# A transformer layer on one core: weights split in pieces behind the first queries, and the end of attention folded into the first feed-forward batch

**Profiler page.** How to read it: one execution, slowest core, us unless ns; L and a number is a source line. 1 busy time by engine, 2 the same in 40 slices (tenths; PEclk the granted TensorE clock), 3 DMA queues, 4 the chain that set the end, 5 groups by cost and what they waited for, 6 DMA issues and landing times.

```text
span 1253.0 us, 18846 instructions
## 1 busy us (share of the span) xinstructions
PE 1164.9 (93%) x5680; PEld 799.2 (64%) x5680; DVE 1007.6 (80%) x1366; ACT 700.9 (56%) x1601; POOL 661.0 (53%) x496
## 2 busy tenths in 40 slices
PE   5989999999999999999999999999767999999995
PEld 4755565566556556556565566566346888888885
DVE  3698989899899988989998898999644666777764
ACT  2466566566666656666575666666433455444551
POOL 1455565565656665566566565666314244444354
PEclk9999999999999999999999999999977999999998
DMA  6378787788978878887887888788861010111011
GB/s 264 71 186 190 172 199 184 187 200 200 207 183 197 196 184 198 202 205 190 197 199 182 194 203 202 181 195 197 207 180 51 18 51 33 50 50 43 24 34 34
DMA packets 108686, 192.35 MB, mean 154 GB/s; under 512 B 30056, under 2 KB 67312, under 8 KB 108016
## 3 DMA queue, kind: packets, MB, share of 16 engines
q1 hardware_dynamic: 107376, 187.80, 61.0%
q10 hardware_dynamic: 1280, 4.20, 1.4%
HBM read 44.06 MB, written 9.44 MB: 43 GB/s over the span
## 4 chain that ended last, share of the span: by engine, by line
PE 42%; SPq 26%; DVE 12%; DMA 6%; issue 6%; ACT 4%; POOL 2%; POOLq 0%; DVEq 0%; ACTq 0%
SPq L329 23%; PE u_bank L479 8%; DMA arena<-arena 5%; DVE arena L961 4%; PE s_bank L619 4%; PE s_bank L620 4%; PE s_bank L621 4%; PE s_bank L515 3%; PE q_bank L449 3%; DVE neg_max L1014 3%; PE s_bank L516 3%; PE s_bank L517 3%; PE z_bank L638 2%; PE z_bank L636 2%; PE z_bank L637 2%
## 5 line engine op out<-in xcount | busy, mean ns | idle before, releaser
L791 ACT ACTIVATE arena<-s_bank,neg_max 128x512 f32<-128x512 f32 x512 | 347.3, 684 | 201.9 <-DVE neg_max L1014 196.5
L1014 DVE TENSOR_REDUCE neg_max<-s_bank 128x2 f32<-128x1024 f32 x256 | 307.0, 1199 | 45.4 <-PE s_bank L517 44.1
L961 DVE STREAM_TRANSPOSE arena<-arena 128x1024 f32<-128x1024 f32 x256 | 315.5, 1232 | 5.5 <-DMA arena<-arena 5.3
L479 PE MATMUL u_bank<-arena,v_lat 128*64 128x512 f32 x1024 | 250.1, 610 | 25.2 <-DMA arena<-arena 25.0
L1236 POOL TENSOR_TENSOR q_lo<-roped,q_hi 128x512 fp32r<-128x512 f32 x128 | 167.5, 1308 | 194.5 <-ACT q_hi L741 194.5
L515 PE MATMUL s_bank<-k_split,q_hi 128*128 128x512 f32 x512 | 215.4, 421 | 7.6 <-POOL q_lo L1236 4.9
L517 PE MATMUL s_bank<-k_split,q_lo 128*128 128x512 f32 x512 | 201.7, 394 | 0.0
L516 PE MATMUL s_bank<-k_split,q_hi 128*128 128x512 f32 x512 | 201.3, 393 | 0.0
L1277 POOL TENSOR_TENSOR u_lo<-arena,u_hi 128x512 fp32r<-128x512 f32 x64 | 87.1, 1363 | 168.8 <-ACT u_hi L858 168.8
L479 PEld LDWEIGHTS u_bank<-arena,v_lat 128*64 128x64 f32 x1024 | 62.9, 137 | 147.8 <-issue 111.0
L515 PEld LDWEIGHTS s_bank<-k_split,q_hi 128*128 128x128 f32 x512 | 96.6, 189 | 77.6 <-POOL q_lo L1236 37.9
(11 more groups left out here) (148 smaller groups left out, 2108.8 us busy)
## 6 DMA issues: line engine op xcount, KB each, us to landing
arena<-arena SPq DMA_DIRECT2D x1024, 128.0 KB, 2.4
inv_b<-inv_scratch SPq DMA_DIRECT2D x128, 128.0 KB, 3.4
x_t<-in_xT SPq DMA_DIRECT2D x8, 512.0 KB, 5.7
x_b<-in_x SPq DMA_DIRECT2D x8, 512.0 KB, 6.0
k_split<-k_split ACTq DMA_DIRECT2D x16, 256.0 KB, 3.6
x_scratch<-z SPq DMA_DIRECT2D x8, 512.0 KB, 3.9
x_t<-x_scratch SPq DMA_DIRECT2D x8, 512.0 KB, 3.9
x_b<-x_scratch SPq DMA_DIRECT2D x8, 512.0 KB, 3.3
```

The costliest lines, as they stand in the source:

```text
L479: mm = pe.matmul(u_bank[64 * h:64 * h + 64, :], v_lat[:, kt], rhs, start=(kt == 0), stop=(kt == TT - 1))
L791: e = act.activation(probs[:, k % 2, m * SEQ:(m + 1) * SEQ], s_bank[k % 2][:, m], ACT.Exp, bias=neg_max[:, S.buf, j:j + 1], accum_out=sums ...
L961: dve.transpose(rows[:, k // 2, 8 * (k % 2):8 * (k % 2) + 8], probs[:, k % 2].rearrange("p (a g c) -> p a g c", a=8, g=4)).then_inc(turned ...
L1014: dve.tensor_reduce(neg_max[:, S.buf, 2 * k:2 * k + 2], s_bank[k % 2][:], AX.X, ALU.max, negate=True).then_inc(rowmax[k], 1)
```

**Old kernel.**

- median of three runs: 1251.37 us
- the profiled execution's own time: 1254.82 us
- its span in the trace: 1253.0 us
- PE busy: 1164.9 us, 93%
- DVE busy: 1007.6 us, 80%
- ACT busy: 700.9 us, 56%
- POOL busy: 661.0 us, 53%
- mean granted TensorE clock: 0.978

**Reference program.**

```python
# x: (8, 512, 256) float32; 16 heads, rank 64, nope 128, rope 64
q = (x @ wq_a_w + wq_a_b) @ wq_b_w + wq_b_b        # per head: q_nope 128, q_pe 64
ckv = x @ wkv_a_w + wkv_a_b                        # compressed_kv 64, k_pe 64
kv = compressed_kv @ wkv_b_w + wkv_b_b             # per head: kv_nope 128, v 128
q_pe, k_pe = rope(q_pe), rope(k_pe)                # one k_pe for all heads
scores = einsum('bqhd,bkhd->bhqk', [q_nope, q_pe], [kv_nope, k_pe]) / sqrt(128)
attn = einsum('bhqk,bkhd->bqhd', softmax(scores), v) @ wo_w + wo_b
x = layernorm(x + attn)
gate = x @ Wg + bg                                 # 8 experts, the 6 best chosen
w = softmax over the chosen, for the 6 routed experts
routed = sum_n w_n * ((silu(x @ Wgate_n + bgate_n) * (x @ Wup_n + bup_n)) @ Wdown_n + bdown_n)
share = silu(x @ Ws_up + bs_up) @ Ws_down + bs_down   # 2 shared units of 128
out = layernorm(x + routed + share)
```

**Modification.** In the opening, the first two heads' weights and the first pair's `wq_raw` are loaded by ScalarE's queue as small transfers, beside SyncE's, which now begins with `w_a` and `x_t`. Two of the 16 absorbing matmuls come ahead of the latents, the others between and behind the first queries; `wq_split` is made in three pieces (pair 0, pairs 1 to 3, pairs 4 to 7), the last two inside the pipeline.

At the other end, `w_in` is loaded at the start into a tile of its own and is split in the last attention step (ScalarE high, GpSimd low). The rows of batch 1 are loaded ahead of the last regrouping. The values of item 7 and the projections of items 6 and 7, the residual and its statistics, and the split of `w_out` now lie inside units 1 to 5 of the first feed-forward batch. That batch waits for `z_set` only ahead of its first `down_unit`, and turns its routing weights after unit 1. Its next batch's routing moves from unit 1 to unit 3. The `SLOT` table is rotated by one.

```diff
...
-        wq_raw = view(0, 3072).rearrange("p (a c m) -> p a c m", a=PAIRS, c=3)
-        wqn = view(3072, 2048).rearrange("p (h i) -> p h i", h=HEADS)
-        wkn = view(5120, 1024).rearrange("p (h j) -> p h j", h=HEADS)
+        wq_raw = view(10240, 3072).rearrange("p (a c m) -> p a c m", a=PAIRS, c=3)
+        wqn = view(2048, 2048).rearrange("p (h i) -> p h i", h=HEADS)
+        wkn = view(4096, 1024).rearrange("p (h j) -> p h j", h=HEADS)
...
-        raw_in = view(2048, DC * 2 * ROUTED * HID)
-        raw_sh = view(5120, DC * SHARED * HID)
-        raw_out = view(0, UNITS * DIM).rearrange("p (u n) -> p u n", u=UNITS)
-        half_pre = view(6144, 2 * SEQ).rearrange("p (m q) -> p m q", m=2)
-        tanh_pre = view(7168, 2 * SEQ).rearrange("p (m q) -> p m q", m=2)
-        hidden = view(8192, 2 * SEQ).rearrange("p (m q) -> p m q", m=2)
+        raw_in = sb("raw_in", [P, DC * 2 * ROUTED * HID])
+        raw_sh = rot
+        raw_out = view(2048, UNITS * DIM).rearrange("p (u n) -> p u n", u=UNITS)
...
-            for dst, src, loaded in ((wqn, t["wqn"], m_loaded), (wkn, t["wkn"], m_loaded), (b_qn[:], t["b_qn"], m_loaded),
-                          (wq_raw, t["wq_raw"], q_loaded), (b_q[:], t["b_q"], q_loaded),
-                          (w_a[:], t["w_a"], k_loaded), (x_t[:], t["xT"][:, :, 0:SEQ], xt_loaded),
-                          (b_a[:], t["b_a"], k_loaded), (rope[:], t["rope"], k_loaded),
-                          (ident[:], t["ident"], k_loaded),
-                          (wv, t["wv"], g_loaded), (wo, t["wo"], g_loaded), (b_v[:], t["b_v"], g_loaded),
-                          (b_o[:], t["b_o"].to_broadcast([P, DIM]), g_loaded),
-                          (x_b[:], t["x"][0], x_loaded)):
+            for dst, src, loaded in ((w_a[:], t["w_a"], wa_loaded), (x_t[:], t["xT"][:, :, 0:SEQ], xt_loaded),
+                                     (b_a[:], t["b_a"], k_loaded), (rope[:], t["rope"], k_loaded),
+                                     (ident[:], t["ident"], k_loaded),
+                                     (wq_raw[:, 1:], t["wq_raw"][:, 1:], q_loaded),
+                                     (wv, t["wv"], g_loaded), (wo, t["wo"], g_loaded), (b_v[:], t["b_v"], g_loaded),
+                                     (b_o[:], t["b_o"].to_broadcast([P, DIM]), g_loaded),
+                                     (x_b[:], t["x"][0], x_loaded)):
                 sp.dma_start(dst, src).then_inc(loaded, 16)
...
+            sp.dma_start(raw_in[:], t["w_in"]).then_inc(fw_in_loaded, 16)
...
+            sp.wait_ge(q_added[1], BATCH * PAIRS + 1)
+            sp.dma_start(raw_sh[:], t["w_sh"]).then_inc(fw_loaded, 16)
             regroup(Item(sp, last, PAIRS - 2))
 
             sp.wait_ge(pt_set[0], 1024 * BATCH)
-            sp.dma_start(raw_sh, t["w_sh"]).then_inc(fw_loaded, 16)
-            sp.dma_start(raw_in, t["w_in"]).then_inc(fw_loaded, 16)
+            sp.dma_start(sel_raw, t["sel"]).then_inc(fw_late_loaded, 16)
+            sp.wait_ge(y_turned, 1)
+            sp.dma_start(y_tok.rearrange("p t d -> p (t d)"), x1_dram[1]).then_inc(y_loaded, 16)
             regroup(Item(sp, last, PAIRS - 1))
-
             sp.dma_start(raw_out, t["w_out"]).then_inc(fw_late_loaded, 16)
-            sp.wait_ge(pt_set[1], 1024 * BATCH)
-            sp.dma_start(sel_raw, t["sel"]).then_inc(fw_late_loaded, 16)
             sp.wait_ge(z_set, BATCH + 1)
...
-            sp.wait_ge(y_turned, 1)
-            sp.dma_start(y_tok.rearrange("p t d -> p (t d)"), x1_dram[1]).then_inc(y_loaded, 16)
...
-            pe.wait_ge(m_loaded, 16 * 3)
-
-            for h in range(HEADS):
-                mm = pe.matmul(bank[h // 8][:, (h % 8) * 64:(h % 8) * 64 + 64], wqn[:, h], wkn[:, h],
-                               start=True, stop=True)
-            mm.then_inc(m_made, 1)
-
-            for h in range(HEADS):
-                r = 64 if h % 2 == 0 else 0
-                mm = pe.matmul(bank[2][r:r + 64, h:h + 1], wkn[:, h], b_qn[:, h:h + 1], start=True, stop=True)
-            mm.then_inc(m_made, 1)
+            def absorbed(heads, place):
+
+                for h in heads:
+                    pe.matmul(place(h), wqn[:, h], wkn[:, h], start=True, stop=True)
+
+            def absorbed_bias(heads):
+                for h in heads:
+                    r = 64 if h % 2 == 0 else 0
+                    mm = pe.matmul(bank[2][r:r + 64, h:h + 1], wkn[:, h], b_qn[:, h:h + 1], start=True, stop=True)
+                mm.then_inc(m_made, 1)
+
+            def in_first(h):
+                return bank[0][:, h * 64:h * 64 + 64]
+
+            def in_rest(h):
+                at = (h - 2) * 64
+                return z_bank[:, at // SEQ, at % SEQ:at % SEQ + 64]
...
+            pe.wait_ge(first_m_loaded, 16 * 3)
+            absorbed(range(2), in_first)
+            absorbed_bias(range(2))
+            pe.wait_ge(wa_loaded, 16)
             latent(0, q_bank, first)
             latent(1, bank[3], first)
             pe.wait_ge(wq_lo_set, 1)
             pe.wait_ge(cq_set, 1)
             pe.wait_ge(k_read, 1)
-            for c in (2, 0, 1):
-                query(first, c)
+            query(first, 2)
+            pe.wait_ge(m_loaded, 16 * 2)
+            absorbed(range(2, 6), in_rest)
+            query(first, 0)
+            absorbed(range(6, 10), in_rest)
+            query(first, 1)
+            absorbed(range(10, HEADS), in_rest)
+            absorbed_bias(range(2, HEADS))
+            pe.wait_ge(k_loaded, 16 * 3)
             pe.wait_ge(k_full, 1)
             values_turned(u_bank, first)
...
+            project(items[4])
             pe.wait_ge(exp_done[2], BATCH * PAIRS + 1)
-            pe.wait_ge(exp_done[3], BATCH * PAIRS + 1)
-            turn(0)
-            project(items[4])
+            turn(0, 0)
             for kt in range(TT):
                 values_of(items[6], kt)
+            pe.wait_ge(small_loaded, 16 * 6)
+            route(0, bank[4])
             project(items[5])
-            pe.wait_ge(small_loaded, 16 * 6)
-            route(0, bank[2])
-            for kt in range(TT):
-                values_of(items[7], kt)
-            project(items[6])
-            project(items[7])
...
+                def weights_turned():
+                    pe.wait_ge(route_step, pe.snap(ROUTE_STEPS * b + ROUTE_STEPS))
+                    for q in range(TT):
+                        mm = pe.transpose(bank[4][0:EXPERTS, q * P:(q + 1) * P], w_tok[:, q], ident[:])
+                    mm.then_inc(w_turned, 1)
+
                 if not first:
 
                     pe.wait_ge(h_set[0], at[0])
-                for q in range(TT):
-                    mm = pe.transpose(bank[4][0:EXPERTS, q * P:(q + 1) * P], w_tok[:, q], ident[:])
-                mm.then_inc(w_turned, 1)
+                    weights_turned()
                 pe.wait_ge(y_hi_set, b1)
                 pe.wait_ge(y_lo_set, b1)
...
+                    if first and u == SHARED:
+                        pe.wait_ge(in_lo_set, BLOCKS)
...
+                            else:
+                                pe.wait_ge(exp_done[3], BATCH * PAIRS + 1)
                             turn(pe.snap(b + 1))
+                            if first:
+                                weights_turned()
                         if not first:
                             down_unit(before_b, UNITS - 1)
-                        if more:
+                        if more and not first:
                             route(pe.snap(b + 1), bank[5])
+                    if first and u == 2:
+                        for kt in range(TT):
+                            values_of(items[7], kt)
+                        project(items[6])
+                    if first and u == 3:
+                        project(items[7])
+                        route(pe.snap(b + 1), bank[5])
...
+                    if first and u == 3:
+                        pe.wait_ge(fw_hi_set, 4)
+                        pe.wait_ge(fw_lo_set, 2)
+                        pe.wait_ge(z_set, BATCH + 1)
                     if u >= 3:
+                        if first:
+                            pe.wait_ge(out_lo_set, (u - 3) // 2 + 1)
                         down_unit(b, u - 3)
...
+            for dst, src, loaded in ((wqn[:, 0:2], t["wqn"][:, 0:2], first_m_loaded), (wkn[:, 0:2], t["wkn"][:, 0:2], first_m_loaded),
+                                     (b_qn[:], t["b_qn"], first_m_loaded),
+                                     (wq_raw[:, 0], t["wq_raw"][:, 0], first_q_loaded), (b_q[:], t["b_q"], first_q_loaded),
+                                     (wqn[:, 2:], t["wqn"][:, 2:], m_loaded), (wkn[:, 2:], t["wkn"][:, 2:], m_loaded)):
+                act.dma_start(dst, src).then_inc(loaded, 16)
+
+            def weights_high(a0, a1):
+                act.copy(wq_split[:, a0:a1, 0, :], wq_raw[:, a0:a1].rearrange("p a c m -> p a (c m)")).then_inc(wq_hi_set, 1)
+
             act.wait_ge(m_made, 1)
-            act.wait_ge(q_loaded, 16 * 2)
-            for k in range(2):
```

(195 more changed lines are left out.)

39 lines of the change are left out of this document (22 added, 17 removed).

**Effect.** New time over old: 0.9889, so faster.

The changed kernel took 1240.17 us (median of 4 runs, 1235.86 to 1243.54) beside 1252.35 us for the kernel before (4 runs): ratio 0.9889, 95% interval 0.9866 to 0.9913. Timed again in a later series it took 1243.08 us (6 runs, 1241.04 to 1247.75) beside 1254.20 us: 0.9917, 0.9893 to 0.9940. So the change is worth about 11 to 12 us by the medians and 10 to 14 us by the two ratios, some 1%. Its first profiled execution was its fastest, 1235.86 us, so that trace shows more gain (span 1234.1 us, 18.9 us less) than the medians do.

The account below looks back on a forecast made before the run. PE was taken as 93% busy over most of the span, with steady steps unchanged; savings where it starves, 9.5 us in the opening and 11 us in the run-out, sum to 20.5 us, giving 1231 us, range 1221 to 1243 us.

Parts of the forecast that it names:

- The wait for the rows goes: Run-out, end of attention: TensorE's 7.5 us wait for the rows of feed-forward batch 1 disappears.
- The end: Run-out up to unit 2 of batch 0: same progress 18 us earlier, 7 us given back, saving 11 us.
- partly at a low clock: Last regrouping to unit 2 of batch 0: PE busy for only about 20 of 33.1 us, partly at low clock.
- First reader of the latents at 8 to 9 us, first score at 20 us: Opening: reader at 8 to 9 us, then 9.6 us plus about 1.5 us; first score near 20 us, 11 us earlier.
- The other splits give back 1.5 us: First steps: the remaining splits return about 1.5 us on VectorE and ScalarE, leaving the opening a 9.5 us saving.
- The loss by blocked queues: Batch 0's in-order queues block each other 20 us or more, opening lost: about 1253 us; within 0.5% 0.05, slower 0.02.

**Why the time fell, and why the prediction held where it did.**

The prediction was 1231 us, with a range of 1221 to 1243 us; 1240.17 us was measured. Direction and range held, the centre was 9 us too low: of 20.5 us forecast (9.5 from the opening, 11 from the end), 11 to 12 came. The end gave a little more than its 11 us, the opening about a third of its 9.5.

**Main cause.** The gain comes from the end of attention. With only the run-out and the first feed-forward batch changed, the kernel took 0.9896 of the time before (0.9879 to 0.9913), 13 us less, about as much as the whole change with its 0.9889. With only the opening changed it took 0.9975 (0.9958 to 0.9991), 3 us less. In the kernel before TensorE waited 7.5 us, ahead of the turn (the transposition of the rows) of feed-forward batch 1, for rows whose load stood in SyncE's order behind the store of attention's last rows. Moving that load alone, in the kernel before, gave 0.9937 (0.9916 to 0.9959), 7.9 us.

The remaining 5 us or so of the end's 13, by difference, belong to the other changes there taken together: the early load and split of `w_in`, and the interleaving. They were not run apart, so their shares are open. The traces show both at work. In the kernel before, ScalarE ran nothing for 17.1 us while it waited for `w_in`, and TensorE then waited 5.3 us for ScalarE's copy of the turned rows (timelines of ScalarE and of PE, kernel before):

```profile
914.02 0.62 ACT L831 CAST q_hi<-arena 128x512 fp32r<-128x512 f32 x1 [17.06 <-DMA arena<-in_w_in]
```

```profile
918.40 3.75 PE L597 MATMUL s_bank<-w_g,roped 128*128 128x128 f32 x16 [5.31 <-ACT roped L838]
```

In the changed kernel `w_in` is loaded at the start, both waits are gone, and units 0 and 1 run from 911.79 us on, before the last item's values and projections.

**The wait for the rows goes, 7.5 us.** Right: the trace lost 7.5 us between the last score and the last batch when that load was moved alone.

**The end: 18 us to be had by moving units into TensorE's 5.7 us wait for the regrouping and the gap around it, 7 us given back by the residual, the split of the output weights and the routing, 11 us saved.** The net size was near (13.4 us in the trace of the change, 13 us timed alone), by luck: two misses offset each other. More than 18 us was to be had. With a single wait of ScalarE moved (below) the stretch behind attention is 24.0 us shorter than in the kernel before. The 5.7 us wait was not filled. In the changed kernel TensorE waits there for 7.5 us, since units 0 and 1 stand behind the values of item 6 in its order; what they fill is the place of the 5.3 us wait for ScalarE (timeline of PE, kernel after):

```profile
902.84 5.70 PE L488 MATMUL u_bank<-arena,v_lat 128*64 128x512 f32 x16 [7.52 <-DMA arena<-arena]
```

The clock also rose by more than a forecast of "partly at a low clock" says: over 906 to 956 us the granted clock was 0.67 before, 0.92 after, and 0.99 with ScalarE's wait moved.

The give-back was larger than 7 us and had another reason. For the routing TensorE waited only 1.0 us, until VectorE had read its product. What was given back is 8.1 us at 916 to 924 us and a slow stretch behind it: ScalarE stood at the head of the feed-forward batch on a wait for the output weights, whose transfer SyncE issues behind the last regrouping, and so didn't empty unit 0's bank. These weights are first read in unit 3. With that one wait moved to unit 3 the kernel took 1227.61 us, 0.9799 (0.9777 to 0.9821), and the stretch behind attention shrank by 10.5 us, from 296.38 to 285.85 us. The printed lines of the diff don't show the wait. It stands ahead of the batch in ScalarE's program in both kernels: the change moved the reading of the weights into unit 3 and left the wait for them where it was, and the prediction counted ScalarE's work there and passed over the wait. By the PSUM page of the Trainium skill (PSUM — Partial Sum Buffer, Engine vs sequencer instructions) the queues of ScalarE, VectorE and GpSimd are strictly first in, first out; the 10.2 us for which ScalarE ran nothing, with a full bank waiting for it and then two, agree.

**First reader of the latents at 8 to 9 us, first score at 20 us.** The reader was late by 3 to 4 us. `w_a` and `x_t` had landed by 7.6 us, but the first latent's four matmuls took 3.8 us and a piece of the split stood ahead of the reader on VectorE, so it started at 12.2 us. The way from there to the first score took 10.3 us in that trace, beside 9.6 us before and 11.1 us forecast, but that it was so near is luck. When the changed kernel was run again it took 15.1 us, and in five executions with this opening the first score started at 22.48, 23.23, 25.19, 27.62 and 27.86 us, late by 2.5 to 8 us. Behind the first query TensorE had to wait for the other weights to be absorbed, `wkn`, until 16.24 us in the first of these and 17.39 us in the kernel run again, and the same matmuls from there to the first score took 6.2 and 10.2 us. Their granted clock from 20 to 30 us was 0.66 and 0.50.

**The other splits give back 1.5 us, the opening saves 9.5 us.** This step failed by most: the opening alone saved 3.1 us of the time. A part of the shortfall is the late first score. Another comes behind it: one item on, the lead of the changed kernel's trace had shrunk from 8.9 to 4.7 us. What a run shows to cost there is the split of pairs 4 to 7, 2.8 us on VectorE in front of the next item's row maximum:

```profile
41.19 1.19 DVE L1062 TENSOR_TENSOR g_lo<-z_bank,g_hi 128x1024 fp32r<-128x1024 f32 x1
42.30 2.78 DVE L990 TENSOR_TENSOR wq_split<-arena,wq_split 128x1536 fp32r<-128x1536 f32 x1
45.01 1.21 DVE L1094 TENSOR_REDUCE neg_max<-s_bank 128x2 f32<-128x1024 f32 x1
```

(Timeline of VectorE, kernel after, 20 to 55 us; no row shows idle time.) TensorE ran out of work for 3.6 us there, and in the kernel run again its granted clock was 0.83 in the window behind it, 50 to 60 us. With the split moved one block ahead, into idle time of VectorE, the wait was 0.9 us, the clock 1.00, and the kernel took 1236.68 us in place of 1243.08 us. The prediction priced the split as work spread over two engines and not as a delay in front of the maximum that all of the item waits for.

**The loss by blocked queues, 1253 us, given a small chance.** It was the right kind of event, but it kept TensorE waiting for 8.1 us and not 20, and it took back a part of the end's gain and not all.

**What to carry to other kernels.**

When stages are interleaved, look through every wait at the head of the new stage on every engine, and move it to the first instruction that reads what it guards: here one such wait kept back 10.5 us of the trace. Before restructuring, look for a load that is only late because it is queued behind an unrelated store; here that meant moving two lines and gave 8 us. Work pushed off a start-up path is free only in a slot that the trace shows idle; in front of a reduction that all of the next item waits for, it costs its length and then clock.

**What the runs showed of the hardware.**

The opening of one and the same program scatters with TensorE's clock. First score at 22.48 us in one execution of the changed kernel and at 27.62 us in another; the second had a granted clock of 0.50 from 20 to 30 us (1.2 of 2.4 GHz), with PE busy for all 10.00 us:

```profile
10.00:20.00 10.00, 5.78 (x18) 3.57 (x17) 4.10 (x7) 3.77 (x7) 0.00 (x0) 0.85 1.02 428
20.00:30.00 10.00, 10.00 (x61) 9.01 (x60) 2.53 (x5) 3.58 (x6) 5.39 (x4) 0.50 0.82 290
```

In the 10 us before, PE was busy for 5.78 us; in the first execution it was busy for 8.23 us there, and the ten after were granted 0.66. In both the fall in clock came behind a stretch in which TensorE had waited, longer in the slower one.

Short VectorE instructions with two inputs in SBUF ran three times as long while GpSimd split the output weights. VectorE and then GpSimd, kernel after, 890 to 972 us:

```profile
911.83 0.42 DVE L1173 TENSOR_TENSOR arena<-gate 128x256 f32<-128x256 f32 x1
...
943.72 1.39 DVE L1173 TENSOR_TENSOR arena<-gate 128x256 f32<-128x256 f32 x1
945.15 1.40 DVE L1175 TENSOR_TENSOR arena<-arena,before 128x256 f32<-128x256 f32 x1
946.58 0.42 DVE L1178 TENSOR_TENSOR arena<-arena 128x256 f32<-128x256 f32 x1
```

```profile
939.65 2.51 POOL L1372 TENSOR_TENSOR g_lo<-arena,g_hi 128x512 fp32r<-128x512 f32 x2 [3.19 <-ACT g_hi L949]
942.13 1.27 POOL L1387 TENSOR_TENSOR u_lo<-arena,u_hi 128x512 fp32r<-128x512 f32 x1
943.37 2.89 POOL L1372 TENSOR_TENSOR g_lo<-arena,g_hi 128x512 fp32r<-128x512 f32 x2
```

The same instruction took 0.42 us with GpSimd idle and 1.39 us beside it, and the third was short again once GpSimd's last piece had ended at 946.26 us. The page SBUF — State Buffer of the Trainium skill (SBUF: two separate sides) says that the port pair which the two engines share is an exclusive lock, held for a whole instruction; the surplus of about 1 us on an instruction, with GpSimd's at 1.3 to 1.4 us, agrees. The 13 routing steps took from 941.00 to 948.55 us in place of 4.2 us a batch earlier; TensorE had other work in that time and waited only 1.0 us for the first of the steps, so this cost little here. Whether it would cost more without that work was not tried.
